# Six of the eight batch layernorms around a pair stage moved into the stage, which is written out turn by turn

**Profile.** How to read it: one execution, slowest core, us unless ns; L and a number is a source line. 1 busy time by engine, 2 the same in 40 slices (tenths; PEclk the granted TensorE clock), 3 DMA queues, 4 the chain that set the end, 5 groups by cost and what they waited for, 6 DMA issues and landing times. The chain is left out here.

```text
span 3724.1 us, 58265 instructions
## 1 busy us (share of the span) xinstructions
PE 3443.1 (92%) x20083; PEld 2069.3 (56%) x20083; DVE 1391.2 (37%) x3265; ACT 1750.4 (47%) x2521; POOL 254.9 (7%) x316
## 2 busy tenths in 40 slices
PE   4999999999999999999999999487979889888997
PEld 2555555555555555555555555266855445457886
DVE  4222122222222122122121222525467768676565
ACT  3444444444444444444444444325526556554433
POOL 0000000000000000000000000060011111112211
PEclk9999999999999999999999999588969999999998
DMA  6100000100000100000100000394344344332212
GB/s 243 63 18 18 12 18 18 35 18 18 12 18 18 35 18 18 18 18 12 40 18 12 18 18 20 117 329 159 104 95 69 53 64 70 64 96 88 68 56 79
DMA packets 138539, 211.02 MB, mean 57 GB/s; under 512 B 12688, under 2 KB 102704, under 8 KB 137264
## 3 DMA queue, kind: packets, MB, share of 16 engines
q1 hardware_dynamic: 129968, 182.12, 17.9%
q0 software_dynamic: 8320, 25.17, 2.0%
HBM read 129.38 MB, written 77.59 MB: 56 GB/s over the span
## 5 line engine op out<-in xcount | busy, mean ns | idle before, releaser
L479 ACT ACTIVATE probs<-f_ps 128x1024 f32<-128x1024 f32 x1027 | 981.8, 1024 | 1097.3 <-PE f_ps L371 1097.3
L383 PE MATMUL acc<-probs,nat 128*64 128x512 f32 x4096 | 963.6, 602 | 0.0
L383 PEld LDWEIGHTS acc<-probs,nat 128*64 128x64 f32 x4096 | 259.8, 136 | 501.7 <-issue 420.0
L371 PE MATMUL f_ps<-uv_high 64*128 64x512 f32 x2054 | 446.1, 431 | 2.2 <-issue 1.2
L924 ACT ACTIVATE att_probs<-att_st 128x1024 f32<-128x1024 f32 (+3 forms) x388 | 297.4, 812 | 278.9 <-PE att_st L853 278.6
L371 PE MATMUL f_ps<-uv_low,uv_high 64*128 64x512 f32 x2054 | 404.8, 390 | 0.0
L371 PE MATMUL f_ps<-uv_high,uv_low 64*128 64x512 f32 x2054 | 401.2, 387 | 0.0
L836 PE MATMUL att_s<-att_k_stack,att_q_stack 96*128 96x512 f32 x836 | 299.6, 408 | 54.4 <-issue 31.6
L530 DVE TENSOR_TENSOR total<-misc,total 128x512 f32<-128x512 f32 x132 | 91.3, 692 | 548.1 <-PE misc L395 548.1
L959 DVE CUSTOM_DVE_ANT_0 att_unused<-att_s,att_mask 128x128 bf16<-128x128 f32 (+3 forms) x554 | 254.6, 484 | 92.0 <-PE att_s L836 88.0
L510 DVE TENSOR_SCALAR proj<-misc 128x512 f32<-128x512 f32 x132 | 91.3, 692 | 495.5 <-PE misc L412 495.5
(11 more groups left out here) (222 smaller groups left out, 4366.1 us busy)
## 6 DMA issues: line engine op xcount, KB each, us to landing
w<-packed_factors SPq DMA_DIRECT2D x68, 512.0 KB, 3.8
sorted_rows<-zeros SPq DMA_DIRECT2D x72, 128.0 KB, 2.0
moe_rows<-sorted_rows SPq DMA_DIRECT2D x72, 128.0 KB, 2.0
sorted_out<-moe_res SPq DMA_DIRECT2D x72, 128.0 KB, 1.7
att_k_stack<-qk_high SPq DMA_DIRECT2D x36, 256.0 KB, 7.2
att_q_stack<-qk_high SPq DMA_DIRECT2D x72, 128.0 KB, 6.1
att_v_win<-v_aug SPq DMA_DIRECT2D x18, 512.0 KB, 9.9
packed_factors<-factor_records SPq DMA_DIRECT2D x8, 1024.0 KB, 9.8
```

Of the source, the lines that this page charges most:

```text
L371: last = nc.tensor.matmul(f_ps[:, RUN_OF[s][1], h, :], mine[part, kind, rows], other[part, 1 - kind, cols], start=(n == 0), stop=(n == 2))
L383: last = nc.tensor.matmul(acc[h * R:(h + 1) * R, :], nat[par][:, kind, blk, h * R:(h + 1) * R], probs[:, n % 2, i, h, :], start=(blk == 0) ...
L479: nc.scalar.activation(probs[:, n % 2, i, :, :], f_ps[:, i, :, :], ACT.Sigmoid).then_inc(probs_ready, 1)
```

**Old kernel.**

| what | value |
|---|---|
| time, median of 3 runs | 3728.01 us (3725.44 to 3730.28) |
| the profiled execution | 3725.57 us, span 3724.1 us |
| TensorE matmul busy | 3443.1 us, 92% of the span |
| VectorE, ScalarE, GpSimd busy | 1391.2, 1750.4, 254.9 us |
| from 300 to 2200 us (inside the pair stage) | TensorE busy 1898.49 of 1900, VectorE 403.39, ScalarE 907.44, GpSimd 5.37 |
| granted clock there, as a share of full speed | 1.00 |
| GpSimd `ao_h`, 128x256 f32 add (a later stage) | 730 ns each |
| ScalarE table load at the start | 1.28 us |
| queue of instruction loads | 3.33 MB, 0.4% of 16 engines' span |

**Task.**

```python
x = L0_attn_qz                                    # (4, 1024, 256)
# pair stage ("attn"), C = 16 heads of R = 64, u and v are (1024, 256)
z = layernorm(x)
qz_u = (z @ u.T * SCALE) ; qz_v = (z @ v.T * SCALE)          # split in 16 heads
message_F = einsum('bcsr,bctr->bcst', qz_u, qz_v)
qh = sigmoid(message_F)
qh_v1 = einsum('bcst,bctr->bcsr', qh, qz_v)
qh_v2 = einsum('bcst,bcsr->bctr', qh, qz_u)
x = x + (qh_v1 @ u + qh_v2 @ v) * SCALE
# second half: y = layernorm(x), then dense attention and FFN, and a top-2 mixture of 8 experts
y = layernorm(x)
x = x + dense_path(y) + sparse_path(y)
```

**Patch.** The loop of the pair stage is written out over its 32 turns. The first turn's G jobs, the last turn's P and N jobs and the scores after the last turn no longer exist, nor does the zeroing of the messages. The first layernorm stage handles batch 0 alone, the second one batch 3 alone (4 parts of 2 tiles each). The other six batch layernorms (batches 1 to 3 of the first kind, 0 to 2 of the second) are each done inside one turn, turns 2, 10, 12, 18, 20 and 28: statistics on VectorE in runs 0 and 1, the root on ScalarE in run 3, the scaling of the rows on GpSimd, four L jobs on TensorE in runs 8 to 11 (each 4 transposes into `misc`), a copy of each to SBUF on VectorE, and the split into high and low parts on GpSimd. The normalized rows of the second kind go to memory and are loaded again (batches 0 to 2) beside the second layernorm stage. Both kinds of normalized values share one pair of buffers. GpSimd's scatter waits for the loaded rows too.

```diff
-    PARTS = 8
+    PARTS = min(8, tiles // 2)
...
+    N_AT = {8: 0, 9: 1, 10: 2, 11: 3}
+    L_AT = {8: 0, 9: 1, 10: 2, 11: 3}
+    LG = 4
+    NORMS = {}
+    for b in range(batches):
+        if b + 1 < batches:
+            NORMS[b * pairs + 2] = (len(NORMS), b + 1, False)
+        if b >= 1:
+            NORMS[b * pairs + 4] = (len(NORMS), b - 1, True)
+    order = [("P", 0, i) for i in range(4)] + [("N", 0, i) for i in range(4)]
+    for turn in range(TURNS + 1):
+        for n in range(len(RUNS)):
+            if turn < TURNS and turn in NORMS and n in L_AT:
+                order.append(("L", turn, L_AT[n]))
+            if n in G_AT and turn >= 1:
+                order.append(("G", turn - 1, G_AT[n]))
+            if n in P_AT and turn + 1 < TURNS:
+                order.append(("P", turn + 1, P_AT[n]))
+            if n in N_AT and turn + 1 < TURNS:
+                order.append(("N", turn + 1, N_AT[n]))
+    JOB = {job: i for i, job in enumerate(order)}
...
-            with sp.Fori(0, TURNS, 2) as t0:
-                for par in range(2):
-                    turn = t0 + par
-                    sp.wait_ge(misc_read, turn * JOBS + NEW + 4)
+            for turn in range(TURNS):
+                par = turn % 2
+                if turn >= 1 and turn + 1 < TURNS:
+                    sp.wait_ge(misc_read, JOB["G", turn - 1, 3] + 1)
                     load(1 - par, turn + 1, 1, natural_in)
-                    sp.wait_ge(misc_read, turn * JOBS + NEW + 8)
+                if turn + 2 < TURNS:
+                    sp.wait_ge(misc_read, JOB["P", turn + 1, 3] + 1)
                     load(par, turn + 2, 0, turned_in)
+                if turn in NORMS:
+                    number, b, second = NORMS[turn]
+                    if second:
+                        for g in range(LG):
+                            sp.wait_ge(z_done, number * LG * 2 + 2 * g + 2)
+                            sp.dma_start(batch_rows(y_rows, b)[:, 2 * g:2 * g + 2, :], z[:, g % 2, :, :]).then_inc(y_out[g % 2], 16)
+                if turn + 1 in NORMS:
+                    number, b, second = NORMS[turn + 1]
+                    if number >= 1:
+                        sp.wait_ge(z_done, number * LG * 2)
+                    if second:
+                        sp.wait_ge(x1_out, 16 * (b + 1))
+                    sp.dma_start(rows[:, :, :], batch_rows(x1 if second else x, b)).then_inc(rows_in, 16)
...
+            def normalize(number, g):
+                for t in (2 * g, 2 * g + 1):
+                    nc.gpsimd.tensor_scalar(z[:, g % 2, t % 2, :], rows[:, t, :], rstd[:, t:t + 1], shift[:, t:t + 1],
+                                            ALU.mult, ALU.add).then_inc(z_done, 1)
+            def split_z(turn, g):
+                number, b, _ = NORMS[turn]
+                n = number * LG + g
+                col = b * seq + 2 * g * P
+                part = z_turned[:, g % 2, :].rearrange("p (k c) -> p k c", k=KT)
+                pool.wait_ge(misc_read, JOB["L", turn, g] + 1)
+                nc.gpsimd.tensor_copy(zh[:, :, col:col + 2 * P], part).then_inc(z_high_done, 1)
+                pool.wait_ge(z_high_done, n + 1)
+                nc.gpsimd.tensor_tensor(zl[:, :, col:col + 2 * P], part, zh[:, :, col:col + 2 * P].bitcast(F32),
+                                        ALU.subtract).then_inc(z_low_done, 1)
...
+                if turn in NORMS:
+                    number, b, second = NORMS[turn]
+                    pool.wait_ge(rstd_done, 2 * number + 2)
+                    if number >= 1:
+                        pool.wait_ge(z_high_done, number * LG)
+                        if kept_before(number):
+                            for i in range(2):
+                                pool.wait_ge(y_out[i], 16 * kept_before(number) // 2)
+                    normalize(number, 0)
+                    normalize(number, 1)
+                    for g in range(LG):
+                        split_z(turn, g)
+                        if g + 2 < LG:
+                            if second:
+                                pool.wait_ge(y_out[g % 2], 16 * (kept_before(number) // 2 + g // 2 + 1))
+                            normalize(number, g + 2)
...
+            def l_job(turn, g):
+                misc_free(("L", turn, g))
+                pe.wait_ge(z_done, NORMS[turn][0] * LG * 2 + 2 * g + 2)
+                for j in range(2):
+                    for k in range(KT):
+                        last = nc.tensor.transpose(misc[:, k * 2 * P + j * P:k * 2 * P + (j + 1) * P],
+                                                   z[:, g % 2, j, k * P:(k + 1) * P], ident[:, :])
+                last.then_inc(misc_ready, 1)
...
+            for turn in range(TURNS):
+                par = turn % 2
+                more = turn + 1 < TURNS
+                for n, run in enumerate(RUNS):
+                    ahead = n + 1 < len(RUNS)
+                    if not ahead and more:
+                        pe.wait_ge(split_done, turn * 2 + 4)
+                    if ahead or more:
                         for s in RUNS[n + 1] if ahead else RUNS[0]:
+                            before = (turn if ahead else turn + 1) * STEPS + sigmoid_of(s) + 1
+                            if before >= 1:
+                                pe.wait_ge(probs_ready, before)
                             f_step(par if ahead else 1 - par, s)
+                    if turn in NORMS and n in L_AT:
+                        l_job(turn, L_AT[n])
+                    if n == 0:
+                        pe.wait_ge(misc_read, JOB["N", turn, 3] + 1)
+                    for s in run:
+                        msg_step(par, s, turn)
+                    if n in G_AT and turn >= 1:
                         if n == 0:
+                            pe.wait_ge(msg_low_ready, turn * GROUPS)
+                            pe.wait_ge(natural_in, 16 + turn * 16)
+                        g_job(1 - par, turn - 1, G_AT[n])
+                    if n in P_AT and more:
+                        if P_AT[n] == 0:
+                            pe.wait_ge(turned_in, 32 + turn * 16)
+                            if (turn + 1) % pairs == 0:
+                                pe.wait_ge(z_low_done, LG * (NORMS[turn + 1 - pairs + 2][0] + 1))
+                        p_job(1 - par, turn + 1, P_AT[n])
+                    if n in N_AT and more:
+                        n_job(turn + 1, N_AT[n])
...
+                    if turn in NORMS and n == 3:
+                        act.wait_ge(vars_done, NORMS[turn][0] + 1)
+                        nc.scalar.activation(std[:, :], var_eps[:, :], ACT.Sqrt).then_inc(std_done, 1)
...
+            def statistics(turn, half):
+                number = NORMS[turn][0]
+                part = range(half * BLK // 2, (half + 1) * BLK // 2)
+                if half == 0:
+                    dve.wait_ge(rows_in, 16 * number + 16)
+                for t in part:
+                    nc.vector.bn_stats(stats[:, t, :], rows[:, t, :]).then_inc(stats_done, 1)
+                for t in part:
+                    dve.wait_ge(stats_done, number * 2 * BLK + half * BLK + t % (BLK // 2) + 1)
+                    nc.vector.bn_aggr(mean_var[:, t, :], stats[:, t, :]).then_inc(stats_done, 1)
+                if half == 1:
+                    dve.wait_ge(stats_done, (number + 1) * 2 * BLK)
+                    nc.vector.tensor_scalar(var_eps[:, :], mean_var[:, :, 1], EPS, None, ALU.add).then_inc(vars_done, 1)
+            def scales(turn):
+                number = NORMS[turn][0]
+                dve.wait_ge(std_done, number + 1)
+                nc.vector.reciprocal(rstd[:, :], std[:, :]).then_inc(rstd_done, 1)
+                dve.wait_ge(rstd_done, 2 * number + 1)
+                nc.vector.scalar_tensor_tensor(shift[:, :], mean_var[:, :, 0], -1.0, rstd[:, :], ALU.mult,
+                                               ALU.mult).then_inc(rstd_done, 1)
+            def keep_z(turn, g):
+                n = NORMS[turn][0] * LG + g
+                if n >= 2:
+                    dve.wait_ge(z_low_done, n - 1)
+                dve.wait_ge(misc_ready, JOB["L", turn, g] + 1)
+                nc.vector.tensor_copy(z_turned[:, g % 2, :], misc[:, :]).then_inc(misc_read, 1)
...
+                for n, run in enumerate(RUNS):
+                    if normal and n in L_AT:
+                        keep_z(turn, L_AT[n])
+                    if run[-1] % BLK == BLK - 1:
+                        low(run[-1] // BLK, turn)
+                    if n in G_AT and turn >= 1:
+                        add_g(turn - 1, G_AT[n])
+                    if n in P_AT and more:
+                        keep_proj(turn + 1, P_AT[n])
+                        if P_AT[n] % 2 == 1:
+                            split(1 - turn % 2, turn + 1, P_AT[n] // 2)
+                    if n in N_AT and more:
+                        keep_nat(1 - turn % 2, turn + 1, N_AT[n])
+                    if normal and n < 2:
+                        statistics(turn, n)
```

(184 more changed lines are left out.)

52 lines of the change are left out of this document (23 added, 29 removed).

**Forecast.** TensorE was taken to bound the pair stage, while layernorm stages leave it waiting. 3728 us, less 62 saved, plus 16 for L jobs and 3 for stalls, gave 3685; the stated forecast was 3684 us, range 3664 to 3708.

**Outcome.** Faster: a run takes 1.7% less time than it did.

| | before | after |
|---|---|---|
| time, median | 3728.88 us (3725.44 to 3730.28) | 3665.47 us (3665.11 to 3667.29) |
| ratio after to before | | 0.983, 95% interval 0.9818 to 0.9842 |
| span of the profiled execution | 3724.1 us | 3663.8 us |
| TensorE, GpSimd busy | 3443.1, 254.9 us | 3411.0, 322.4 us |
| packets of the larger queue of instruction loads | 203 | 160 |

What follows compares the result with a forecast made beforehand.

Steps and rivals of the forecast that it cites:

- The shorter first layernorm: First layernorm stage, where TensorE waits: 4 groups of tiles instead of 16, about 9 us instead of 31.8, 23 us saved.
- The shorter second layernorm: From 2339.55 us to the router, 34.6 us: the 12 groups that go are worth about 22 us.
- the wait ahead: Ahead of the second layernorm's transposes: the 17.05 us of TensorE waiting stay.
- Work on nothing: Pair stage: four P and four G jobs go, 12.5 us, and four N jobs with one run's scores, 4.8 us.
- The price of the moved transposes: Pair stage: 24 L jobs added on TensorE, each at most 0.66 us, cost 16 us.
- 3 us for stalls: Allowance of 3 us added to the time for stalls of `misc` and contention.
- The strongest way to the other side: Pair stage: written-out code or half-speed GpSimd pauses TensorE some 2 us in each of 32 turns, about 3749 us; slower: 0.07.

**Why the prediction was right in direction and 19 us short.**

**The main cause.** The time fell by 63.4 us (3728.88 to 3665.47, ratio 0.983) for three reasons, priced here from the two traces. Layernorm work moved from stages in which TensorE waits, which became 42 us shorter, into one in which it is always busy, where it costs only its four transposes per group of two tiles, 14 us: a net gain of 28. TensorE was rid of work on turns that don't exist, 17.6 us. The rest, about 13 us, has to do with code and was not forecast: 2.8 because the pair stage's loop no longer returns to its start, and 10.0, by luck, in the attention stage, which the change doesn't edit but whose code it moves to another place. With the pair stage written out and all layernorms left outside, the kernel took 3695.9 us; so about 30 us are the layernorms', and about 33 came with the writing out, the missing work and the code together. The forecast was 3684 us (3664 to 3708); the time lies 1.5 us inside the low end of the range, and the predicted gain of 44 us was too small.

**The shorter first layernorm: right, its size partly by luck.** The prediction took 23 us for 12 groups of tiles less. The factor stage starts at 20.30 instead of 43.57 us, 23.3 us earlier, and the first scores 23.6 us earlier. From the first transposes to the factor stage it took 11.3 us, not the 9 it had been given, 20.5 less than the 31.8 before; the other 2.8 came from the start of the stage, which the sum left as it was: with parts of two tiles instead of four the transposes begin at 8.96 instead of 11.75 us.

**The shorter second layernorm: right in kind, its size off.** Predicted were 22 us between the first transposes and the router; that stretch fell from 34.64 to 19.25 us, 15.4, and 3.0 more came from the wait ahead (17.05 to 14.07 us), which the prediction held to be fixed. The rest went into a new wait: the 3 MB load of the rows kept by the pair stage was queued ahead of the stage's own stores, and the router's first matmul came after 9.43 us of idle TensorE. With the load queued behind the stores that idle time was 2.32 us, the stretch 12.04 us (2305.72 to 2317.76), 22.6 less than before, and the kernel took 3660.1 us. So the 22 us were right without that load, on which the prediction had put no price.

**Work on nothing: right, its size partly by luck.** Predicted were 17.3 us for jobs of the first and the last turn: four that multiply the messages out (G), four projections (P), four sets of transposes and the scores of one run. The prices of G and P, 1.58 and 1.55 us, were read from a row each that holds only the products with the high parts; those with the low parts have rows of their own (148.6 and 105.2 us in all). But busy times of matmuls overlap, and by the step to the next work a P job takes 1.58 us (2272.09 to 2273.67 before) and a G job 1.62 (2227.91 to 2229.53 after), so the prices came out all the same. The first turn fell from 68.95 to 62.46 us (6.5), and the last, up to its G jobs, from 68.27 (2245.12 to 2313.39) to 57.12 us (2225.18 to 2282.30), 11.2: together 17.6.

**The price of the moved transposes: 5 us too high.** For the 24 L jobs, each the four transposes of one group, 24 x 0.66 us and 3 us for stalls were predicted, 19 us. A turn with a layernorm takes 71.28 instead of 68.92 us, 2.4 for four jobs; six such turns are 14 us. An L job's 0.66 us of busy time overlaps the next matmul, which starts 0.58 us after it (272.04 to 272.62), and no stall is seen: between 300 and 2200 us TensorE is busy 1900.00 of 1900 us. GpSimd needs 3.0 us per group, where 4.4 had been estimated from its 730 ns for an add of 128x256. Its subtraction takes 1273 ns for 128x512, where VectorE's like one in the pair stage (`uv_low`) takes 1226 for 128x1024. The Trainium skill, GPSIMD Engine Reference, section 4.1 "Engine selection", says that GpSimd takes roughly twice VectorE's time with two inputs; the trace agrees (2.1 times for each column). With one input it was slower here too: its rounding takes 609 ns for 128x512, VectorE's (`uv_high`) 695 for 128x1024, so 1.75 times for each column.

**The step that failed: no term for where code lies.** The sum held every stage that the change doesn't edit at its old time, and it had no term for code. Two came in. In the pair stage, turns in which the loop returned were up to 0.4 us longer than the others (three of the 15 not at all); written out, that is gone, 2.8 us in all. The larger one lies in the attention stage, which the change didn't edit: it became 10.0 us shorter because TensorE's three pauses at its loop's return fell from 31.6 to 19.6 us (where 2 us of that went isn't traced). In them TensorE resumes only after packets of instructions have landed. With 31 instructions that do nothing added ahead of that loop in the old kernel, the pauses fell to the same 19.6 us and the kernel took 3716.0 instead of 3729.5 us; so the 12 us come from where the loop's code lies, and the change's buffers and traffic aren't needed for them. The old kernel loads ten packets of code in a pass of that loop, every other kernel here nine. Which places are good isn't known: 225 such instructions in the new kernel, meant to put the loop at the old place modulo 256 instructions, brought the pauses to 22.2 us, not 31.6.

Without these two code terms the gain by the spans is 47.5 us, near the forecast, in part because misses cancel: the second layernorm gave 3.6 us less than predicted and the transposes cost 5 less.

The Trainium skill, Runtime: NRT & Kernel Launch, section "Instruction fetch mechanics", says that instructions come in 16 KiB blocks, prefetched in sequence, and that a taken branch out of the blocks at hand stops the engine until its target has been fetched. The trace agrees on the blocks (16,384 bytes) and in the attention loop (6 to 11 us a return); in the pair stage's loop a return cost at most 0.4 us, so there TensorE didn't wait out a stop of that length. Why the two loops differ isn't shown. One difference is in the traces: at a return in the attention stage the DMA engines are busy with data first (842 packets of data and none of q8's code from 2994.45 to 2998.00 us after the change), and at one in the pair stage no data moved (one packet of code and nothing else from 239.5 to 242 us before). That code queues behind data there is a guess, as no run changed the traffic.

**The strongest way to the other side did not come.** It supposed that written-out code, or GpSimd at half the assumed speed, costs TensorE 2 us in each turn. A written-out turn without a layernorm takes 68.92 us against 68.94, and GpSimd took 3.0 us per group where 4.4 had been assumed.

**The sum again**, by what the traces show: first layernorm -23.6, second -18.4, work on nothing -17.6, returns of the pair loop -2.8, attention -10.0, transposes +14.0, together -58.4 us of the -60.3 between the two spans; the remaining 1.9 are small differences at the start of the pair stage, in its turns and in the later stages.

**What to carry to other kernels.**

Work of a stage in which the main engine waits is worth moving into one that this engine fills, if what lands on it there is small (42 us against 14 here): price that share by the step between starts, not by busy time (0.58 against 0.66 us for a group's transposes). Look at what a moved result must be loaded back for, and queue that load behind the stores that a stage's end waits for (5.4 us here). When code ahead of a loop changes in length, look at the pauses at the loop's return in both traces before crediting or blaming the edit: here 12 us moved with 31 instructions.

**What the runs showed of the hardware that was not expected.**

A return to a loop's start cost TensorE 6 to 11 us in the attention stage and at most 0.4 us in the pair stage, though TensorE is busy up to the return in both. Increments of a semaphore may not be free on TensorE: with 225 of them ahead of the attention stage the wait for its first matmul was about 16 us longer (37.6 instead of 21.5 us), an estimated 70 ns for each. The run doesn't part them from the code that they add: one more packet of code lands in that wait (2673.55 to 2711.16 us). With 31 of them the wait stayed at 21.5 us.
